# The last quarter of a state sum placed behind a unit's up group, and a silu placed ahead of the centred rows

### What is the reference?

```python
g = jnp.einsum('bsd,edf->ebsf', h, Wg)
u = jnp.einsum('bsd,edf->ebsf', h, Wu)
expert_outs = jnp.einsum('ebsf,efd->ebsd', jax.nn.silu(g) * u, Wd)
...
scores = jnp.einsum('bhtd,bhsd->bhts', Q, K) / scale
ret = jnp.einsum('bhts,bhsd->bhtd', scores * Dmask[None], V)
...
mu = jnp.mean(ret, axis=-1, keepdims=True)
var = jnp.mean(jnp.square(ret - mu), axis=-1, keepdims=True)
ln = (ret - mu) / jnp.sqrt(var + LN_EPS) * ln_gamma + ln_beta
```

### What was edited?

In a pass of the loop TensorE now sums three of the four parts of the state between the gate group and the up group of the ninth unit (n = 8), and the fourth part behind the up group. ScalarE now does that unit's silu and the `h_hi` of the unit before ahead of the copy and the square of the centred rows. The last batch keeps its order: it has no units. No instruction is added or taken away.

```diff
 # ScalarE
             def batch(b, first=False, last=False):
                 for n in range(UNITS):
-                    if not first:
+                    mean_late = n == 8 and not last
+                    if not first and not mean_late:
                         chain(n, b, b - 1, last)
...
                     if n >= 1 and not last and not ahead and (n - 1 >= PLAIN if first else n - 1 not in HIGH_DVE):
                         h_high(b * UNITS, n - 1)
+                    if not first and mean_late:
+                        chain(n, b, b - 1, last)
...
 # TensorE
-            def states_out(b, pb):
+            def states_out(b, pb, parts):
 
                 pe.wait_ge(betaT_done, b)
-                for m in range(4):
+                for m in parts:
                     last = gather_out(pb, m)
-                last.then_inc(cen_ready, 1)
+                if parts[-1] == 3:
+                    last.then_inc(cen_ready, 1)
...
                     if n == 8 and not first:
-                        states_out(b, b - 1)
+                        states_out(b, b - 1, (0, 1, 2))
                     if not last:
                         gate_or_up(b, n, first, 1)
+                    if n == 8 and not first:
+                        states_out(b, b - 1, (3,))
```

### Where does the old version spend its time?

One profiled execution on the slowest core, in us unless ns is written; L12 is line 12 of the kernel. 1 busy time (PEld: TensorE's weight loads), 2 busy tenths in 40 slices (PEclk: granted clock), 3 DMA queues, 4 the chain that ended last, 5 costly groups with the idle time before them and its releaser, 6 DMA issues.

```text
span 585.4 us, 11155 instructions
## 1 busy us (share of the span) xinstructions
PE 553.4 (95%) x3906; PEld 497.6 (85%) x3906; DVE 468.6 (80%) x904; ACT 282.4 (48%) x527; POOL 258.4 (44%) x238
## 2 busy tenths in 40 slices
PE   9899999999999999999999999999989999997994
PEld 8889898989998998999888988988966868775763
DVE  3797978788898879888888988798878798757575
ACT  6676355635554644555364435534623142652341
POOL 2755304041424413371626264435579733884122
PEclk9999999999999999999999999999999999998998
DMA  8910000100100110011011001203550000000001
GB/s 297 371 57 1 1 2 20 45 1 27 54 0 0 36 63 0 18 40 59 0 54 70 10 0 54 90 0 107 170 204 7 1 1 1 0 2 1 0 20 54
DMA packets 16585, 28.33 MB, mean 48 GB/s; under 512 B 1434, under 2 KB 11050, under 8 KB 16562
## 3 DMA queue, kind: packets, MB, share of 16 engines
q1 hardware_dynamic: 16562, 28.04, 14.0%
HBM read 22.40 MB, written 5.64 MB: 48 GB/s over the span
## 4 chain that ended last, share of the span: by engine, by line
PE 61%; DVE 19%; issue 11%; POOL 5%; DMA 1%; ACT 1%; DVEq 1%; SPq 0%; POOLq 0%; ACTq 0%
PE pu L308 5%; PE pu L310 5%; PE pu L309 5%; PE pg L308 4%; POOL state L538 4%; DVE state L1061 4%; PE pg L310 4%; PE pg L309 4%; PE acc L308 3%; DVE h_lo L1016 3%; PE acc L309 3%; PE acc L310 3%; PE r L1912 3%; PE acc L1912 3%; PE pu L1904 2%
## 5 line engine op out<-in xcount | busy, mean ns | idle before, releaser
L1031 DVE SCALAR_TENSOR_TENSOR hidden<-hidden,coef,pu 128x512 f32<-128x512 f32 x144 | 106.0, 740 | 60.0 <-PE pu L310 34.5
L827 ACT ACTIVATE hidden<-pg 128x512 f32<-128x512 f32 x144 | 85.3, 598 | 118.1 <-PE pg L310 109.7
L1016 DVE TENSOR_TENSOR h_lo<-hidden,h_hi 128x512 fp32r<-128x512 f32 x134 | 127.6, 954 | 0.9
L538 POOL TENSOR_TENSOR state<-state,qT 128x512 f32<-128x512 f32 x31 | 42.4, 1368 | 131.0 <-DVE state L1061 131.0
L742 ACT ACTIVATE h_hi<-hidden 128x512 fp32r<-128x512 f32 x120 | 75.2, 627 | 42.5 <-DVE hidden L1031 42.5
L308 PE MATMUL pg<-x_hi,w_hi 128*128 (+1 forms) x270 | 81.2, 301 | 0.0
L308 PE MATMUL acc<-h_hi,w_hi 128*128 128x256 f32 x268 | 78.9, 295 | 2.4 <-DVE h_lo L1016 2.4
L308 PE MATMUL pu<-x_hi,w_hi 128*128 (+1 forms) x270 | 77.9, 288 | 0.5 <-DVE hidden L1031 0.5
L309 PE MATMUL pu<-x_lo,w_hi 128*128 (+1 forms) x270 | 76.3, 283 | 0.0
L310 PE MATMUL pu<-x_hi,w_lo 128*128 (+1 forms) x270 | 76.3, 283 | 0.0
L310 PE MATMUL pg<-x_hi,w_lo 128*128 (+1 forms) x270 | 76.3, 282 | 0.0
(11 more groups left out here) (302 smaller groups left out, 1258.4 us busy)
## 6 DMA issues: line engine op xcount, KB each, us to landing
qkvp_scratch<-stage SPq DMA_DIRECT2D x7, 512.0 KB, 2.6
att<-qkvp_scratch SPq DMA_DIRECT2D x2, 1536.0 KB, 7.1
w_raw_third<-experts SPq DMA_DIRECT2D x2, 768.0 KB, 6.6
w_raw_fourth<-experts SPq DMA_DIRECT2D x2, 768.0 KB, 6.7
w_raw<-experts SPq DMA_DIRECT2D x2, 768.0 KB, 6.4
kq<-qkvp_scratch SPq DMA_DIRECT2D x2, 768.0 KB, 4.9
kq<-qkvp_scratch SPq DMA_DIRECT2D x2, 640.0 KB, 4.2
x_sb<-xT SPq DMA_DIRECT2D x9, 128.0 KB, 2.9
```

Of the source, the lines that this page charges most:

```text
L538: nc.gpsimd.tensor_tensor(s, s, qT[:, :].unsqueeze(1).broadcast_to((P, 2, T)), ALU.mult).then_inc(qs_done, 1)
L827: nc.scalar.activation(hidden[:, s:s + 2 * T], pg[n % 2][:, :], ACT.Silu).then_inc(silu_done, 1)
L1016: vec.tensor_tensor(h_lo[:, s:s + 2 * T], hidden[:, s:s + 2 * T], h_hi[:, s:s + 2 * T].bitcast(F32), ALU.subtract).then_inc(lo_done, 1)
L1031: vec.scalar_tensor_tensor(out=hidden[:, s:s + 2 * T], in0=hidden[:, s:s + 2 * T], scalar=coef[:, bass.ds(b * NE + n // 2, 1)], in1=pu[n % ...
```

### How fast was the old version?

| what | before |
|---|---|
| time, median of 3 | 590.24 us |
| time of the profiled execution | 587.19 us |
| its span in the profile | 585.4 us |
| TensorE matmul busy | 553.4 us (95%) |
| TensorE weight load busy | 497.6 us (85%) |
| VectorE busy | 468.6 us (80%) |
| ScalarE busy | 282.4 us (48%) |
| GpSimd busy | 258.4 us (44%) |
| weight loads of the state sum waiting for GpSimd's product | 10.2 us, 10 times |

### What happened to the run time?

The edit saved 1.4% of the run time.

The kernel after took 581.70 us, the median of four runs (580.04 to 585.06), where the kernel before took 590.33 us (four runs): a ratio of 0.9863, with a 95% interval of 0.9816 to 0.9909. Timed once more beside the experiments it took 581.82 us against 589.26 us, 0.9865 (0.9830 to 0.9899). The change makes the kernel 1.4% faster, about three times what was forecast, and outside the forecast range.

A forecast was written before the change was run, and what follows sets the result against it. The prediction took TensorE, busy 95% of the span, to set the loop's pace. A gain of 0.40 us a pass, 2.8 us in seven passes, took 590.2 us to 587.4 us, range 586.0 to 589.2.

The forecast's parts named there:

- The idle time is there in each pass, and the up group goes into it: Before the state's last part, weight loads idle 1.21 us in each of seven passes; the up group, about 0.77 us, fits there.
- A new wait for the square takes half of it back, and 0.40 us a pass are left: At the mean of squares, TensorE arrives about 233.85 but the square ends at 234.16; 0.40 us gained instead of 0.77.
- VectorE gets its operands for this unit some 2 us earlier, but in this stage TensorE doesn't wait for it, so I count nothing for that.: In the ninth unit, VectorE's operands come some 2 us earlier; nothing counted, as TensorE was said not to wait for VectorE.
- inside a pass TensorE's only wait of size is the one that is filled: Inside a loop pass, TensorE's only sizeable wait was said to be the 1.21 us before the state's last part.
- 2.8 us in seven passes: Whole loop: 0.40 us gained a pass at the mean of squares, taken seven times; the last batch keeps its time.
- The slower side: ScalarE's 0.64 us high part delays the centred rows; mean starts 0.24 us later, 591.9 us; slower by over 0.2%: chance 0.04.

### Why the prediction missed the size

The main cause of the measured gain is two savings that hold only together. TensorE's idle time in front of the last part of the state sum is filled with the up group, 0.4 us in each loop pass; and VectorE, which now gets the operands of the ninth unit early, no longer makes TensorE wait for the row norms (`diag`) in the later passes, but for 0.2 us in the last. A mean of squares stands in each loop pass and in the last batch, and cuts the execution into seven stretches. With TensorE's order alone the kernel took 588.61 us and with ScalarE's order alone 588.74 us, both not to be told from the 589.26 us of before; with both it took 581.82 us. In the traces the first six stretches took 322.1 us before, 321.1 and 321.6 us with either half, and 316.8 us with both.

Point by point:

- **The idle time is there in each pass, and the up group goes into it.** Right. The weight loads' wait for GpSimd fell from 1.21 to 0.34 us, and from 10.2 to 4.0 us in total.
- **A new wait for the square takes half of it back, and 0.40 us a pass are left.** Right, in the two early stretches where nothing else moved: 53.34 to 52.92 us and 52.83 to 52.44 us. The loads now wait 0.25 us for the square, and come 3.23 us instead of 3.60 us after the start of GpSimd's last product.
- **"VectorE gets its operands for this unit some 2 us earlier, but in this stage TensorE doesn't wait for it, so I count nothing for that."** This step failed, and with it the claim that inside a pass TensorE's only wait of size is the one that is filled. The rows behind it are of the fourth pass, and a wait of the last pass that is the same there. In the fifth, sixth and last pass of before TensorE waited 0.4, 0.8 and 0.9 us for `diag`. From one mean of squares to the product of `x2T` it takes 10.2 us if `diag` is in time, and in the kernel before, timed again, it took 10.25, 10.24, 10.45, 10.40, 10.75, 11.31 and 12.03 us in the seven stretches; after it took 10.22 or 10.23 us in the first six and 10.96 us in the seventh. The differences add up to 3.1 us, more than the 2.4 us that the six stretches between the first and the last loop pass got from the filled wait.
- **2.8 us in seven passes.** The sum was right for a machine in which nothing but TensorE's order binds: with GpSimd's early scores cut from both kernels, that order gained 2.5 us between the first and the last mean of squares (361.2 against 358.7 us). With the scores in place it gained 0.9 us over the first six stretches, 0.8 us of it in the first two, as the wait for `diag` gave it back from the third pass on. (The seventh filled wait lies ahead of the first mean of squares and can't be read off: in the profiled executions that mean started anywhere from 74.9 to 77.1 us.) So without ScalarE's half the forecast would have been too high, and with it it was too low.
- **The slower side, ScalarE's high part in the way of the centred rows.** It didn't happen: in the fourth pass the high part ran at 232.04 for 0.63 us, and the copy of the centred rows started only at 233.97.

How the 7.5 us between the spans of two profiled executions (586.5 before, 579.0 after) are made up: 5.4 us lie between the first and the last mean of squares (367.0 against 361.6 us). Of these 2.4 us are the filled wait (six passes at 0.4) and 3.1 us `diag`; another 0.8 us is a wait for `pT`, an operand from VectorE for the pooling, in the fifth pass, which one execution of the kernel after had (0.65 us) and one had not, so it is not the change's for sure; and 0.9 us are given back in the last batch, mostly to a wait for `h_lo` (0.43 us in this execution of before, 1.34 us after; the first profiled execution of before had 1.4 us as well, so this is not put down to the change). The other 2.0 us lie behind the last mean of squares (143.98 against 141.95 us), where the granted clock was 0.93 of full speed in the one and 0.96 in the other. The first profiled execution of before needed 142.2 us for that end, at 0.96, 0.2 us more than after. So this part goes with the clock of the execution; whether the kernel after meets the lower clock less often is open. In executions with the same mean granted clock of 0.991 the span was 585.5 us at the median before (7 of 48 runs, 584.6 to 587.3) and 580.3 us after (3 runs, 580.0 to 580.7), 5.2 us apart; at the three other values that runs of both kernels have (one or two runs of after at each), after is 5.6, 8.3 and 8.2 us under before. So the traces explain 5.4 us of the 7.4 to 8.6 us between the medians, the uncertain 0.8 us included, and what makes up the rest stays open.

Why VectorE was late is shown too. Two low parts (`h_lo`, `hidden` less its high part) stand in VectorE's queue ahead of the norm chain. In the kernel before they took 1.48 us in the first two passes, then 2.17, 2.12, 2.47, 3.02 and 3.57 us, as GpSimd's early scores beside them grew (products of queries and keys for the attention over the batch, more with each pass: in the sixth two of them take 1.29 and 1.90 us). With the products of those scores cut the two low parts took 1.48 us in the sixth pass, and the stretch lasted 52.83 instead of 55.66 us; 1.1 us of this is the path through `diag`, and 1.7 us a wait for `pT`. That wait for `pT` the change leaves: it is 1.6 us in the sixth pass of the kernel after, which is why its sixth stretch still takes 54.1 us. The change moves one of the two ahead of GpSimd's products, where it takes 0.68 us.

The low parts are not slowed by a factor but held until GpSimd's instruction is over. In the sixth pass of before GpSimd's product ended at 345.20 and the second low part at 345.75; in that of after they ended at 339.86 and 340.41. All 47 low parts of over 0.9 us in that execution of before ended 0.55 us after a GpSimd instruction that had been running beside them. So starting the pair 0.4 us earlier, as ScalarE's half alone does, gains nothing in the sixth pass, and only a start ahead of GpSimd's products does.

GPSIMD Engine Reference of the Trainium skill, section Key points, says that GpSimd shares its SBUF interfaces with VectorE, with contention for VectorE instructions in a 2-port perf mode or with two SBUF inputs. The trace agrees on the second: the low part (two inputs in SBUF) went from 0.68 to 1.56 us beside GpSimd, while the product `hidden`, with one input in PSUM, took 0.75 us beside it and 0.73 us away from it.

### What carries over to other kernels?

Read the waits of the pacing engine in every pass of a loop, not in one: work that grows from pass to pass (here GpSimd's) turns slack of one pass into a wait of the next. An earlier arrival of the pacing engine is worth nothing where the next operand is not earlier too, so two reorderings that are each worth next to nothing can be worth 1.4% together; try them together before both are dropped. And before a VectorE instruction with two SBUF inputs is moved, see what GpSimd does at that time: ahead of GpSimd's products the low part took 0.68 us, beside them it ended when they did plus 0.55 us, so how long the GpSimd instruction is sets the cost.

### What did the runs show of the hardware?

- A VectorE subtraction of 128x512 f32 with both inputs in SBUF took 0.68 us alone and 1.56 us beside GpSimd's multiply of two SBUF operands (1.83 us in the seventh stretch); two in a row took 1.48 us alone and up to 3.57 us. The length follows GpSimd's instruction: each low part of over 0.9 us ended 0.54 to 0.55 us after it.
- Such a pair could start 0.41 us earlier and still end at the same time (3.02 and 3.41 us long), since GpSimd's work beside it had not moved.
- An instruction with one tensor input was held as well. In the seventh stretch of the kernel after, timed again, the two products that make `diag` took 1.03 us beside a GpSimd product, where the pair takes 0.48 us elsewhere; the first of them (0.83 us long) ended 0.08 us after it:

```profile
396.58 1.83 POOL L592 TENSOR_TENSOR kq<-kq 128x768 f32<-128x768 f32 x1
...
397.66 1.03 DVE L1100 TENSOR_SCALAR diag<-ident,nw 128x128 f32<-128x128 f32 x2
```

- Executions of one kernel scatter by more than the halves of this change were thought to bring: the kernel before took 584.04 to 593.63 us in 29 runs, with a mean granted clock of 0.994 in the quickest and 0.979 in the slowest.
